# Reordering the first recurrent step and the end of a fused graph-network kernel

### What does this kernel compute?

```python
# layer 0: three gated recurrent steps
for i in range(3):
    m = h @ weight[i]                       # weight[i] and w_ih are folded into one matrix per step
    aggr = einsum('bst,bsd->btd', A, m)
    r = sigmoid(i_r + h_r); z = sigmoid(i_z + h_z); n = tanh(i_n + r * h_n)
    h = (1 - z) * n + z * h
# ... two attention layers ...
# layer 3, behind its attention
x = _layernorm(x + attn_out, ln1_g, ln1_b)          # "y" in the kernel
ff = relu(x @ W1.T + b1) @ W2.T + b2
x = _layernorm(x + ff, ln2_g, ln2_b)
# and out = x_before + layer 3
```

### Which lines change?

In the first step, ScalarE runs one small sigmoid early. TensorE folds the first step's weight ahead of the first turning, the second's behind it, and the third's at the end of the first step of stream 0, now in bank B. On VectorE the first folded weight is split ahead of the second set's statistics, the second ahead of the biases, the third inside the loop. In the last layer, the last set's y is turned behind the second half of set 1's second product, where it stood between the halves. The third set's completion moves from VectorE to GpSimd, on both sides of the reciprocal root of the last set's first half. The store queue keeps its order (`STORED`).

```diff
-    fold_b = (banks["A"], banks["B"], banks["F"])
+    fold_b = (banks["A"], banks["B"], banks["B"])
...
     def select(act):
+        act.wait_ge(ident_ready, 2)
+        nc.scalar.activation(early_sigmoid[:], w["minus_half"][:], ACT.Sigmoid)
         act.wait_ge(marks_ready, 4)
...
         def step(t, k, s):
-            if (t, k) == (0, 0):
-                pe.wait_ge(wt.gates_ready, (1, STEPS + 1)[s])
+            if (t, k, s) == (0, 0, 0):
+                pe.wait_ge(wt.gates_ready, 1)
...
-            if (t, k, s) == (0, 0, 0):
-                pe.wait_ge(wt.gates_ready, 2)
+            if (t, k) == (0, 0):
+                pe.wait_ge(wt.gates_ready, (2, STEPS + 1)[s])
             pe.wait_ge(nodes_ready, c + 1)
...
+            if (t, k, s) == (0, 0, 0):
+                pe.wait_ge(wt.gates_ready, 3)
+                wt.fold_gates(pe, range(2, STEPS))
...
-            wt.fold_gates(pe, range(0, 2))
+            wt.fold_gates(pe, range(0, 1))
             to_features(0)
-            wt.fold_gates(pe, range(2, STEPS))
+            wt.fold_gates(pe, range(1, 2))
...
             normalise(nc, dve, norm, GRU, columns_of(x_sb, 0))
-            moments(nc, dve, norm, GRU + 1, x_of(GRU + 1))
+            wt.folded_gates(dve, 0)
+            statistics(nc, norm, GRU + 1, x_of(GRU + 1))
             halve(0, 0, 0)
+            aggregate(nc, dve, norm, GRU + 1)
+            adjacency(0)
+            wt.folded_gates(dve, 1)
             wt.gate_biases(dve)
-            adjacency(0)
-            wt.folded_gates(dve, 0)
             normalise(nc, dve, norm, GRU + 1, columns_of(x_sb, 1))
             agg_low(0, 0, 0)
-            for l in range(1, STEPS):
-                wt.folded_gates(dve, l)
             adjacency(1)
             halve(0, 0, 1)
...
                 if (t, k, s) == (0, 0, 0):
+                    wt.folded_gates(dve, 2)
                     wt.other_weights(dve)
...
+        def complete(f):
+            s = f % 2
+            pool.wait_ge(scaled2_ready, f + 1)
+            nc.gpsimd.tensor_tensor(by_graph(centred2[s][:]), by_graph(centred2[s][:]), every_graph(w["ln2_g_row"]),
+                                    ALU.mult).then_inc(third_gained, 1)
+            second_norm(SETS - 1)
+            pool.wait_ge(third_gained, 1)
+            pool.wait_ge(lifted_ready, f + 1)
+            pool.wait_ge(stored[s], 16)
+            nc.gpsimd.tensor_tensor(xo[s][:], centred2[s][:], columns_of(x_sb, f), ALU.add).then_inc(third_ready, 1)
...
-                if half == 0 and f < SETS - 2:
+                if (f, half) in ((0, 0), (1, 1)):
                     turn_y(f + 2)
...
         def last_ends():
             end(SETS - 1)
-            complete(SETS - 2)
             end(SETS)
...
-            for e in range(1, len(ffn.ENDS)):
+            for e in range(1, SETS - 1):
                 f.second_norm(e)
+            f.complete(SETS - 2)
+            f.second_norm(SETS)
```

More of the change, by code:

```diff
@@ L178, in weights @@
     ident_ready, marks_ready, select_ready = sem("ident_ready"), sem("marks_ready"), sem("select_ready")
-    own_row = mk.sb("own_row", [P, BLOCKS_OF_PAIR])
+    own_row, early_sigmoid = mk.sb("own_row", [P, BLOCKS_OF_PAIR]), mk.sb("early_sigmoid", [P, G])
     fold_mm, high, gates_ready, scores_mm, scores_ready, rest_ready = (
         sem(n) for n in ("fold_mm", "high", "gates_ready", "scores_mm", "scores_ready", "rest_ready"))
-    fold_b = (banks["A"], banks["B"], banks["F"])
+    fold_b = (banks["A"], banks["B"], banks["B"])
     def load_gates(sp):
@@ L1380, in feed_forward @@
     ff_mm, y2_ready, offset2_ready, scaled2_ready = (sem(n) for n in ("ff_mm", "y2_ready", "offset2_ready", "scaled2_ready"))
+    third_gained, third_ready = sem("third_gained"), sem("third_ready")
     mv2_done, var2_ready, rstd2_ready, centred2_done, gained2_done = (
@@ L1387, in feed_forward @@
     ENDS = [(f, range(G)) for f in range(SETS - 1)] + [(SETS - 1, range(0, G // 2)), (SETS - 1, range(G // 2, G))]
-    FINISHED = (0, 1, 3, 2, 4)
+    FINISHED = (0, 1, 3, 4)
+    STORED = (0, 1, 3, 2, 4)
     def out_bank(f, g):
@@ L1400, in store @@
             f, graphs = ENDS[e]
-            sp.wait_ge(xo_ready, FINISHED.index(e) + 1)
+            if e in FINISHED:
+                sp.wait_ge(xo_ready, FINISHED.index(e) + 1)
+            else:
+                sp.wait_ge(third_ready, 1)
             cols = slice(graphs[0], graphs[-1] + 1)
@@ L1432, in gpsimd @@
         parts.first_root, parts.lift, parts.add_rows = first_root, lift, add_rows
-        parts.second_norm = second_norm
+        parts.second_norm, parts.complete = second_norm, complete
         return parts
@@ L1676, in feed_forward @@
     parts = Parts()
-    parts.ENDS, parts.FINISHED = ENDS, FINISHED
+    parts.ENDS, parts.STORED = ENDS, STORED
     parts.sync, parts.gpsimd, parts.tensor, parts.scalar, parts.vector = sync, gpsimd, tensor, scalar, vector
@@ L1748, in _ @@
                 rotations.turn(m)
-            for e in ffn.FINISHED:
+            for e in ffn.STORED:
                 results.store(e)
```

### Where does the old version spend its time?

The page is one execution under the profiler, slowest core; times in us unless marked ns, Lnnn a source line. Parts: engine busy times, 40 slices in busy tenths (PEclk is TensorE's granted clock), DMA queues, the critical chain, the costliest instruction groups (busy, mean ns, idle before and its releaser), DMA issues.

```text
span 243.8 us, 5949 instructions; the slowest of 8 cores (240.2 to 243.8 us)
## 1 busy us (share of the span) xinstructions
PE 206.2 (85%) x2300; PEld 134.2 (55%) x2300; DVE 194.2 (80%) x576; ACT 146.7 (60%) x311; POOL 75.0 (31%) x79
## 2 busy tenths in 40 slices
PE   5777998888999868768778999967989999989980
PEld 1344543445444436556667565744656767867770
DVE  2688999999899986688899998876667689779563
ACT  3028555666655574589787876578446566447630
POOL 3113343433359581111112120079900020131221
PEclk9779999999999997999999999999999999999997
DMA  6991000000000000000000013220000000000111
GB/s 127 259 226 68 3 0 0 3 0 1 3 1 0 0 0 0 3 0 3 3 1 0 0 47 86 67 65 8 3 5 3 3 5 3 0 0 0 46 64 65
DMA packets 4251, 7.13 MB, mean 29 GB/s; under 512 B 640, under 2 KB 2432, under 8 KB 4096
## 3 DMA queue, kind: packets, MB, share of 16 engines
q1 hardware_dynamic: 4224, 6.76, 10.1%
HBM read 4.14 MB, written 1.05 MB: 21 GB/s over the span
## 4 chain that ended last, share of the span: by engine, by line
PE 43%; DVE 31%; issue 9%; ACT 8%; DMA 4%; POOL 2%; DVEq 1%; SPq 0%; POOLq 0%
DMA x_sb<-in_x 4%; DVE norm_z L156 4%; PE bankG L1497 3%; DVE gru_rn L527 3%; DVE gru_split L484 3%; DVE gru_state L557 3%; PE bankF L1273 3%; ACT att_probs L756 2%; DVE gru_kept L552 2%; DVE norm_stats L121 2%; DVE gru_split L482 2%; PE bankH L1284 2%; DVE attn_top L1316 2%; DVE gru_arg L531 2%; PE bankA L1171 1%
## 5 line engine op out<-in xcount | busy, mean ns | idle before, releaser
L145 POOL TENSOR_TENSOR norm_rstd<-norm_vareps,minus_half 128x4 f32<-128x4 f32 x16 | 16.8, 1053 | 54.0 <-DVE norm_vareps L131 54.0
L121 DVE BATCH_NORM_STATS2 norm_stats<-x_sb 128x6 f32<-128x128 f32 x64 | 13.9, 279 | 4.8 <-DMA x_sb<-in_x 4.6
L574 POOL TENSOR_TENSOR gru_zh<-gru_z,gru_state 128x512 f32<-128x512 f32 x8 | 10.2, 1270 | 21.0 <-ACT gru_z L455 21.0
L156 DVE TENSOR_SCALAR norm_z<-x_sb,norm_mv,norm_rstd 128x128 f32<-128x128 f32 x48 | 14.4, 364 | 0.4 <-POOL norm_rstd L145 0.3
L145 POOL TENSOR_TENSOR ffn_norm_rstd<-ffn_norm_vareps,minus_half 128x4 f32<-128x4 f32 x4 | 4.1, 1025 | 30.7 <-DVE ffn_norm_vareps L131 30.7
L1421 POOL TENSOR_TENSOR ffn_rstd<-ffn_vareps,minus_half 128x4 f32<-128x4 f32 (+1 forms) x5 | 5.2, 1031 | 23.2 <-DVE ffn_vareps L1606 23.2
L574 POOL TENSOR_TENSOR gru_zh<-gru_z,gru_first 128x512 f32<-128x512 f32 x4 | 5.1, 1268 | 21.3 <-ACT gru_z L455 21.3
L462 ACT ACTIVATE gru_n<-gru_arg,b_in 128x512 f32<-128x512 f32 x12 | 8.7, 724 | 3.1 <-DVE gru_arg L531 2.9
L452 ACT ACTIVATE gru_r<-bankD,b_rz 128x512 f32<-128x512 f32 x6 | 4.1, 689 | 10.4 <-PE bankD L366 10.4
L1273 PE MATMUL bankF<-attn_probs,v 128*17 128x128 f32 x256 | 10.1, 276 | 0.0
L980 POOL TENSOR_SCALAR h<-h 128x512 f32<-128x512 f32 x4 | 6.0, 1490 | 13.0 <-DVE attn_shift L1332 13.0
(11 more groups left out here) (390 smaller groups left out, 781.9 us busy)
## 6 DMA issues: line engine op xcount, KB each, us to landing
pack<-in_pack SPq DMA_DIRECT2D x1, 1030.5 KB, 10.6
x_sb<-in_x SPq DMA_DIRECT2D x4, 256.0 KB, 10.4
adj<-in_adj SPq DMA_DIRECT2D x4, 256.0 KB, 10.4
attn_turned<-barred SPq DMA_DIRECT2D x8, 96.0 KB, 2.1
out<-ffn_xo SPq DMA_DIRECT2D x3, 256.0 KB, 2.2
wt_gru_pack<-in_gru_pack SPq DMA_DIRECT2D x1, 579.0 KB, 6.1
attn_turned<-barred SPq DMA_DIRECT2D x8, 64.0 KB, 2.4
row_pack<-in_row_pack SPq DMA_DIRECT2D x1, 384.0 KB, 12.2
```

The costliest lines, as they stand in the source:

```text
L121: nc.vector.bn_stats(norm.stats[i % 2][:, g, :], x[:, graph(g)])
L145: nc.gpsimd.tensor_tensor(norm.rstd[s][:], norm.vareps[s][:], w["minus_half"][:], ALU.pow).then_inc(norm.rstd_ready, 1)
L156: inst = nc.vector.tensor_scalar(z[:, graph(g)], x[:, graph(g)], norm.mv[s][:, g, 0:1], norm.rstd[s][:, g:g + 1], ALU.subtract, ALU.mult)
L574: nc.gpsimd.tensor_tensor(zh[s][:], z[s][:], h_of(k, s)[:], ALU.mult).then_inc(zh_ready, 1)
```

### How fast was the old version?

| what | value |
|---|---|
| time, median of 3 runs | 246.18 us (245.78 to 248.93) |
| profiled execution: its own time | 245.68 us |
| its span on the slowest core | 243.8 us (cores 240.2 to 243.8) |
| busy: TensorE, VectorE, ScalarE, GpSimd | 206.2, 194.2, 146.7, 75.0 us |
| chain that ended last, by engine | TensorE 43%, VectorE 31%, issue 9%, ScalarE 8%, DMA 4%, GpSimd 2% |
| granted TensorE clock, 6 to 12, 12 to 18, 18 to 24 us | 0.72, 0.75, 0.97 of full speed |

### Did it help?

New time over old: 0.9951, so close to no change.

The changed kernel takes 245.45 us (median of 20 runs), the one before 247.12 us in 20 runs beside it. Some of the 20 runs before fell in a slower state of the chip (two took 266.8 us), so the comparison is of fast runs alone: a ratio of 0.9951, 95% interval 0.993 to 0.9972, or some 1.2 us less. The forecast was 1.9 us less. The profiled execution took 245.58 us, its span on the slowest core is 243.5 us (cores 240.2 to 243.5), against 243.8 us before. The part between the two changed places differs by up to 4 us from core to core (182.2 to 184.7 us before, 182.6 to 186.5 us after), so two slowest cores cannot be compared end to end.

A forecast was written before the change was run, and what follows sets the result against it. The prediction took a long dependent chain over four engines as the bound, shortened only in the first recurrent step and the last few microseconds: 246.18 - 0.6 (first step) - 1.3 (tail) = 244.3 us, range 242.9 to 245.8.

The forecast's parts named there:

- The forecast's own way to come out slower: TensorE's lower clock over moved early work (+0.5 us), GpSimd's 2.5 us operations delaying both last roots (+0.6 us): 247.3 us.
- up to 1.9: First step: aggregation about 1.1 us earlier and the 1.28 us table load moved away, together up to 1.9 us at first sigmoid.

### Why was the prediction right in direction and wrong in size?

The kernel got faster by about 1.2 us, a ratio of 0.9951, where 1.9 us were forecast. The main cause of the measured outcome: turning the last set's y later gave 0.82 us and the reordered first step 0.3 to 0.6 us, but handing the third set's completion to GpSimd, forecast to give 0.6 us, took 0.31 us away, because GpSimd's sum holds up VectorE's last work. The tail, from VectorE's sum of set 0 in the last layer to VectorE's last instruction, fell from 27.44 to 26.93 us, by 0.51 us, where the forecast had 1.3 us.

- **Late turning of y.** Turning the last set's y behind the second half of set 1's second product was forecast to give 0.7 us, held back by ScalarE: a choice between ScalarE's 0.54 us of idle time and TensorE's 1.60 us wait, not a sum. With only the completion put back on VectorE, the tail was 26.62 us against 27.44 before: 0.82 us. The mechanism was right: TensorE's 1.60 us wait for that y is gone, and the activations behind set 0's scaling limit what follows (ScalarE runs them without a gap, and TensorE waits 0.48 us for one of them).
- **The completion on GpSimd: the step that failed.** The completion is a product and a sum on the third set. The forecast took their 0.69 + 0.69 us off VectorE, put back a 0.6 us delay of the reciprocal root behind GpSimd's product, and kept "0.6 us", though 1.38 - 0.6 is 0.78. The root did come 0.70 us later relative to the statistics (1.80 us behind their start instead of 1.10); it stood behind the product, and VectorE's variance, which it needs, was held until the product's end as well (0.87 us instead of 0.17). What the sum left out is that GpSimd's sum holds up VectorE itself: the finish of the last set's first half took 1.55 us instead of 0.62, another 0.93 us on the path. 1.38 - 0.70 - 0.93 is -0.25 us; the undone move measured -0.31. With the sum cut to four columns the finish fell to 0.61 us and the tail from 26.93 to 25.98; with the whole sum moved behind the finish the tail was 26.52, 0.10 us less than with VectorE doing the completion. So the overlap with VectorE's instructions is the cause, not GpSimd's 1.28 us per operation.
- **It could be read before.** In the trace of before, VectorE's 128x128 scaling of a weight (line 275) took 0.60 us beside a GpSimd operation. The timeline there:

```profile
23.52 0.62 POOL L575 TENSOR_SCALAR gru_keep<-gru_z 128x512 f32<-128x512 f32 x1
...
23.62 0.60 DVE L275 TENSOR_SCALAR pack<-pack 128x128 f32<-128x128 f32 x1
```

  After the change the same scaling runs behind GpSimd's operation and takes 0.22 us. The forecast's own way to come out slower had GpSimd take 2.5 us an operation beside VectorE. GpSimd's product and sum took 1.28 and 1.26 us; the stall came on the other engine.
- **The first step.** The reordered weights and the early sigmoid were forecast to give 0.6 us, between 0.3 and 0.8. From VectorE's first normalisation to stream 1's first candidate sum, the mean of eight cores fell from 18.04 to 17.44 us, the shortest core from 17.37 to 17.05: 0.3 to 0.6 us. The size held, the steps to it less so. The aggregation of stream 0 came 0.5 us earlier on the mean, not 1.1 as forecast. It no longer waits for the folded weight, but on four of the eight cores 0.59 to 0.63 us for VectorE's adjacency, a wait that the forecast did not have. The split of the first weight, moved ahead, fills waits of VectorE ahead of the state's split, such as 1.49 us for the second set's data on the profiled core before; on the quickest cores that split starts no earlier (2.95 us behind the first normalisation before, 2.94 after). Ahead of the state's split the mean gain is 0.32 us, behind it 0.28. The first sigmoid came 1.36 us earlier on the mean, of the "up to 1.9" forecast, and over half of that went back into VectorE, as forecast: the third weight's split now stands between sigmoid and stream 1's aggregation. From the state's first split to stream 1's candidate sum the shortest core took 14.41 us before and 14.10 after. The early sigmoid alone, in the old order, left it at 14.4 us on all eight cores: VectorE, busy with weights without a gap, used the sigmoid no sooner. The new order without the early sigmoid took 14.93 us on the shortest core, since VectorE, emptied ahead of the sigmoid, waited some 0.84 us for it. On such cores each half of the change needs the other. On the profiled core before, whose granted clock was 0.75 from 12 to 18 us, VectorE did wait 0.79 us for the first sigmoid; what the early sigmoid alone gives such a core is not shown.
- **What stays open.** Whether the third weight's split would cost less ahead of the loop: the attempt put TensorE's fold of it back in front of the turning of stream 0's split as well, and the means hardly differ (14.42 and 14.38 us); on the one core where that fold was out of the way the stretch was 13.83 us, 0.27 us under the shortest with the whole change, which points to a gain of that size without showing it. The whole times cannot part the variants (of two the intervals overlap, the others ran once), so these terms rest on the traces' stretches. In the tail they repeat within 0.04 us over the eight cores; the first step's means rest on eight cores with spreads of 2 us and more, as the data arrive and as TensorE's clock is granted. The three products just ahead of the first aggregation took 0.81 us at full clock; on one of the eight cores before and on four after they took 1.3 to 1.5 us, so the mean gain mixes the change with the clock. The 0.3 us between the shortest cores does not.

### What carries over to other kernels?

Work moved from VectorE to GpSimd can cost the path more than VectorE sheds (here 1.38 us shed, 0.70 + 0.93 us put back): look at what VectorE runs in exactly those microseconds, and for a VectorE instruction of the same form that is long beside a GpSimd one. Where one engine is full, taking a wait off another (here a table load off ScalarE) may gain nothing until the full engine's order is changed too. For terms below half a per cent, measure a fixed stretch on every core of a trace: here it told 0.31 us apart where the whole times did not.

### What did the runs show of the hardware?

In the two places of the tail that grew, GpSimd and VectorE did not share time freely: VectorE, whose instruction came second, was held. Its 0.17 us sum on a 128x2 tile ended with GpSimd's product (234.99 and 234.97), and the first instruction of the finish, with two inputs in SBUF (the memory of the tiles), took 1.29 us instead of 0.35 and ended 0.15 us after GpSimd's sum (237.14 and 236.99). VectorE's centring beside GpSimd's root, with an input in PSUM, kept its 0.60 us. The Trainium skill, page "SBUF — State Buffer", section "SBUF: two separate sides", says that the port pair which the two share "is an exclusive lock, not a bandwidth split": whoever starts first holds it for the instruction, if VectorE's has two SBUF inputs or runs in a two-port mode. The trace agrees with that, by the two endings above; that the sum, with its one SBUF input, ran in a two-port mode no row shows. Both instructions ended sooner after GpSimd's than they take alone (0.02 against 0.17 us, 0.15 against 0.35 us), so either only a part of each was held, or the ends of GpSimd's spans are rough; which of the two is not shown. It also goes the other way: GpSimd's root of four columns took 1.38 us beside VectorE's completion of set 1, which had started first (230.18 and 230.35 after the change), and 1.01 us at 215.22, where VectorE ran nothing with two inputs in SBUF.

Up to the first step's sigmoid, the early sigmoid brought the table loads on ScalarE from two of 1.28 us to one: placed ahead of the first activation, its load took the place of the load that stood there (both start at 0.72 us).
